# A cross-attention, attention and feed-forward kernel written anew: keys in column quarters on 32-partition groups, half of them turned by VectorE, and ten of the second softmaxes beside the feed forward

## The edit

The kernel is written anew, with the same float32 and float16 arithmetic on TensorE.

- Keys are loaded by column quarters: partition group a (32 partitions) holds 32 keys of each block of 32, of the columns of quarter a. A half (h) of each quarter is a slot of its own; there are three. Rows of a transfer are 256 numbers (1 KB) in place of 512.
- Half 0 of the keys is turned by VectorE, 32x32 blocks, in SBUF; half 1 by TensorE as before. The scores take the columns in that order, and the 257th key is a column of the turned keys.
- Weighted sums are products 32 keys deep on 32x32 blocks of the array, with 256 columns, into four banks, one for each quarter. The exponentials are written four times over so that one transpose puts them on all four groups.
- Six tiles' second softmaxes are spread over tiles 2 to 13 of the attention, ten over tiles 2 to 13 of the feed forward.
- Wq is summed before tile 1. Odd blocks of weight rows are converted by ScalarE and scaled by GpSimd, even ones scaled by VectorE. Both stages share one block of instructions, and there are no loops.

```diff
-            def turn_chunk(i, p, c):
...
-                for h in range(2):
-                    turn(pair_use(i, c // 2), 2 * (c % 2) + h,
-                         [keys[:, block_slot, 2 * h + b, kc, (c % CPB) * P:(c % CPB + 1) * P]
-                          for b in range(2) for kc in range(KC)])
...
-                for n, d in enumerate(PV_ORDER):
-                    wait(pe, pv_emptied, i * DB + (n - 1))
-                    for kc in range(KC):
-                        for b in range(NB):
-                            mm = nc.tensor.matmul(pvb[n % 2][b * Q:(b + 1) * Q, :],
-                                                  probsT[:, kc, b * Q:(b + 1) * Q],
-                                                  keys[:, slot(d, p), b, kc, :],
-                                                  start=(kc == 0), stop=(kc == KC - 1))
...
-                nc.vector.tensor_tensor_reduce(out=junk[:], in0=xn[:], in1=last[:, p, :], scale=1.0,
-                                               scalar=0.0, op0=ALU.mult, op1=ALU.add,
-                                               accum_out=s_last[:, p:p + 1]).then_inc(last_scored, 1)
...
-                nc.vector.scalar_tensor_tensor(xb[:, p, :], last[:, p, :], row[:, 6:7], xa[:, p, :], ALU.mult,
-                                               ALU.add).then_inc(residual_ready, 1)
...
+SELF_PERIODS = {t: (2 * (t - 2), 2 * (t - 2) + 1) for t in range(2, 14)}
+SELF_TILES = {i: tuple(range(24 + 4 * (i - 2), 28 + 4 * (i - 2))) if i < 6 else
+              tuple(range(40 + 3 * (i - 6), 43 + 3 * (i - 6))) for i in range(2, 14)}
+CONVERT_AFTER = {3: (5,), 5: (7,), 7: (9,), 9: (11,), 11: (13,), 14: (15,)}
+SCALE_BESIDE = {5: 8, 7: 10, 9: 12, 13: 14}
...
+            def load_keys(t, h, b):
+                s = slot_of(t, h)
+                for a in (0, 2, 1, 3):
+                    col = a * QD + h * HALF
+                    sp.dma_start(keys[32 * a:32 * a + 32, s, b],
+                                 ctx_kv[t * NB + b, 0:K - 1, col:col + HALF].rearrange("(c k) n -> k c n", k=32)
+                                 ).then_inc(keys_loaded[s][b], 16)
...
+            for t in range(1, NT):
+                sp.wait_ge(pv_filled, 2 * t - 1)
+                load_keys(t, 1, 0)
+                load_keys(t, 1, 1)
+                store_x1(t - 1)
+                load_keys(t, 1, 2)
+                load_keys(t, 1, 3)
+                if t + 1 < NT:
+                    load_last(t + 1)
+                    sp.wait_ge(x1_stored[(t + 1) % 2], 16 * ((t + 1) // 2))
+                    sp.wait_ge(xn2_ready, t)
+                    load_x(t + 1)
+                    sp.wait_ge(pv_filled, 2 * t)
+                    for b in range(NB):
+                        load_keys(t + 1, 0, b)
...
+            def turn_keys(t, b):
+                s = slot_of(t, 1)
+                pe.wait_ge(keys_loaded[s][b], 64 * slot_use(t, 1))
+                for g in range(2):
+                    for k in range(2):
+                        turn(("keys", t, b, g, k),
+                             [keys[:, s, b, 4 * k + j, g * P:(g + 1) * P] for j in range(4)])
...
+            def score(t, g):
+                if g == 0:
+                    pe.wait_ge(bank_copied, EMPTIED[TURN["xn1", t, 3]])
+                    if t >= 1:
+                        pe.wait_ge(last_prob_ready, t)
+                if g < 2:
+                    pe.wait_ge(keysT_ready, 10 * t + 9 + g)
+                else:
+                    pe.wait_ge(bank_copied, EMPTIED[TURN["keys", t, NB - 1, g - 2, 1]])
+                for c in range(NC4):
+                    for b in range(NB):
+                        mm = nc.tensor.matmul(scores[b * Q:(b + 1) * Q, :], xn1T[:, NC4 * g + c, b * Q:(b + 1) * Q],
+                                              ring[:, g % 2, c, b, :], start=(g == 0 and c == 0),
+                                              stop=(g == 3 and c == NC4 - 1))
+                mm.then_inc(group_scored, 1)
...
+            def weigh_keys(t):
+                if t >= 1:
+                    pe.wait_ge(x1_ready, 4 * t)
+                    pe.wait_ge(qkv_read, t)
+                pe.wait_ge(bank_copied, EMPTIED[TURN["probs", t, 2]])
+                for h in range(2):
+                    for k in range(KB + 1):
+                        for a in range(4):
+                            part = slice(32 * a, 32 * a + 32)
+                            for b in range(NB):
+                                moving = (keys[part, slot_of(t, h), b, k] if k < KB else
+                                          klast[part, t % 2, h * HALF:(h + 1) * HALF])
+                                mm = nc.tensor.matmul(pv[a][b * Q:(b + 1) * Q, h * HALF:(h + 1) * HALF],
+                                                      probsT[part, k, b * Q:(b + 1) * Q], moving,
+                                                      start=(k == 0), stop=(k == KB))
+                    mm.then_inc(pv_filled, 1)
...
+            pe.wait_ge(consts_ready, 2)
+            turn_xn1(0)
+            for t in range(NT):
+                score(t, 0)
+                score(t, 1)
+                turn_last(t)
+                turn_keys(t, 0)
+                turn_keys(t, 1)
+                if t >= 1:
+                    turn_xn2(t - 1)
+                turn_keys(t, 2)
+                if t >= 1:
+                    project(t - 1)
+                turn_keys(t, 3)
+                score(t, 2)
+                score(t, 3)
+                if t + 1 < NT:
+                    turn_xn1(t + 1)
+                turn_probs(t)
+                weigh_keys(t)
+
+            turn_rows(0)
+            turn_rows(1)
+            turn_xn2(NT - 1)
+            turn_rows(2)
+            project(NT - 1)
+            turn_rows(3)
+            turn_xn3(0)
...
+            def exp_scores(t):
+                act.wait_ge(least_ready, t + 1)
+                if t >= 1:
+                    act.wait_ge(bank_full, TURN["probs", t - 1, 2] + 1)
+                nc.scalar.activation(probs[:, 0:KB],
+                                     scores[:, 0:K - 1].rearrange("p (k e) -> p k e", e=32).unsqueeze(2)
+                                     .broadcast_to((P, KB, 4, 32)), ACT.Exp, scale=-1.0, bias=row[:, 0:1],
+                                     accum_out=row[:, 1:2]).then_inc(probs_ready, 1)
+                nc.scalar.activation(row[:, 2:3], scores[:, K - 1:K], ACT.Exp, scale=-1.0,
+                                     bias=row[:, 0:1]).then_inc(last_prob_ready, 1)
...
+            def convert_rows(t):
+                rows = row_home[row_slot(t)]
+                act.wait_ge(rows_loaded[row_slot(t)], rows_landed(t))
+                nc.scalar.copy(rows, rows.bitcast(I32)).then_inc(converted, 1)
...
+            def turn_half(t):
...
+                for b in range(NB):
+                    dve.wait_ge(keys_loaded[s][b], 64 * slot_use(t, 0))
+                    source = keys[:, s, b].rearrange("p k (m e) -> p k m e", e=32)
+                    for g in range(2):
+                        nc.vector.transpose(ring[:, g, :, b, 0:K - 1].rearrange("p m (k e) -> p k m e", e=32),
+                                            source[:, :, NC4 * g:NC4 * (g + 1), :]).then_inc(keysT_ready, 1)
...
+            stats1(0)
+            normalise1(0)
+            dve.wait_ge(consts_ready, 3)
+            turn_half(0)
+            for t in range(NT):
+                own = SELF_PERIODS.get(t, ())
+                if t >= 1:
+                    add_weighed(t - 1)
+                if t == 1:
+                    for c in range(4, W_CHUNKS):
+                        sum_heads(c)
+                    turn_half(1)
+                for u in SELF_PERIODS.get(t - 1, ()):
+                    sum_weighted(u)
+                if t >= 2 and own and own[0] % NS == 0:
+                    find_top(own[0] // NS)
+                if t >= 1:
+                    normalise2(t - 1)
+                if t + 1 < NT:
+                    stats1(t + 1)
+                if t >= 1:
+                    if t == 1:
+                        dve.wait_ge(small_loaded, 64)
+                    qkv_out(t - 1)
+                for u in own[:1]:
+                    sum_probs(u)
+                if t == NT - 1:
+                    find_ranges()
+                least(t)
+                if t + 1 < NT:
+                    normalise1(t + 1)
+                finish_probs(t)
+                for u in own[1:]:
+                    sum_probs(u)
+                if t == 0:
+                    for c in range(4):
+                        sum_heads(c)
+                elif t + 1 < NT:
...
+            def prepare_rows(t):
+                if t % 2 == 1:
+                    scale_rows(t)
+                add_least(t)
...
+            for i in range(2, NT):
+                own = SELF_TILES.get(i, ())
+                for u in own[:1]:
+                    product(u)
+                if i + 1 < NT:
+                    add_self(i + 1)
+                for u in own[:1]:
```

(331 more changed lines are left out.)

1213 lines of the change are left out of this document (451 added, 762 removed).

## What the kernel has to compute

```python
x = x + xattn(layernorm(x), ctx)          # softmax(q k^T) k, keys are the values; (64, 257, 2048)
# attn on each token: 32 heads, one shared k and v of 64 numbers
q = einsum('bsD,Ddh->bsdh', x, Wq) + bq   # Wq (2048, 64, 32)
k = einsum('bsD,Dd->bsd', x, Wk) + bk ; v = the same with Wv, bv
scores = einsum('bsdh,bse->bsde', q, k) * 64 ** -0.5       # summed over the heads
o = einsum('bsde,bse->bsd', softmax(scores, -1), v)        # 64x64 softmax per token
x = x + broadcast of o over the 32 heads
w = q3 / 7 * (max - min) + min            # 2048 x 2048, a range for each group of 32
x = x + einsum('bsi,oi->bso', layernorm(x), w) + bias
```

## Where the time went without the edit

| | |
|---|---|
| median of 3 runs | 1607.85 us (1606.19 to 1609.25) |
| span of the profiled execution | 1608.2 us |
| PE busy | 1424.6 us (89%) |
| DVE busy | 814.7 us (51%) |
| POOL busy | 771.9 us (48%) |
| ACT busy | 481.6 us (30%) |
| DMA | 255.50 MB, mean 159 GB/s |

### One profiled run, no edit

One profiled execution on the slowest core, in us unless ns is written; L12 is line 12 of the kernel. 1 busy time (PEld: TensorE's weight loads), 2 busy tenths in 40 slices (PEclk: granted clock), 3 DMA queues, 4 the chain that ended last, 5 costly groups with the idle time before them and its releaser, 6 DMA issues. The chain is left out here.

```text
span 1608.2 us, 25495 instructions
## 1 busy us (share of the span) xinstructions
PE 1424.6 (89%) x9760; PEld 818.9 (51%) x9760; DVE 814.7 (51%) x964; ACT 481.6 (30%) x897; POOL 771.9 (48%) x703
## 2 busy tenths in 40 slices
PE   6653889999999999999657679999999999999998
PEld 4432655666666666655444444444444444444443
DVE  1638477777777777777588764222222221212120
ACT  4330556555556655665322221000000000000000
POOL 1301888888888888888667962111111111011110
PEclk9876999999999999999869789999999999999999
DMA  9966977777777788776442132011111111111100
GB/s 315 296 218 258 301 262 248 268 255 247 247 250 247 273 287 287 261 243 228 144 155 81 65 123 87 30 50 52 52 52 52 52 52 52 52 52 52 53 26 27
DMA packets 89276, 255.50 MB, mean 159 GB/s; under 512 B 8816, under 2 KB 8816, under 8 KB 74768
## 3 DMA queue, kind: packets, MB, share of 16 engines
q1 hardware_dynamic: 86432, 235.96, 42.8%
q0 software_dynamic: 2800, 18.94, 3.2%
HBM read 221.32 MB, written 33.55 MB: 158 GB/s over the span
## 5 line engine op out<-in xcount | busy, mean ns | idle before, releaser
L524 ACT COPY keysT<-bank 128x512 f32<-128x512 f32 x512 | 273.5, 594 | 305.4 <-PE bank L426 305.4
L426 PE MATMUL bank<-ident,keys 128*128 128x128 f32 x2048 | 280.4, 282 | 17.2 <-DMA keys<-ctx 13.2
L1016 PE MATMUL y<-w_low,x_small 128*128 128x512 f16 x768 | 292.1, 380 | 0.0
L426 PEld LDWEIGHTS bank<-ident,keys 128*128 128x128 f32 x2048 | 225.1, 143 | 117.4 <-issue 96.4
L188 POOL TENSOR_TENSOR nf<-mv,consts 128x1 f32<-128x1 f32 x48 | 11.9, 249 | 536.4 <-DVE mv L1088 451.8
L1012 PE MATMUL y<-w_high,x_high 128*128 128x512 f16 x512 | 195.1, 381 | 4.9 <-DVE x_small L1106 3.3
L1048 ACT CAST x_high<-turned 128x512 f16<-128x512 f32 x64 | 33.1, 599 | 551.7 <-PE turned L989 551.7
L1122 DVE TENSOR_TENSOR last<-y,last 128x512 f32<-128x512 f32 x56 | 38.7, 690 | 310.7 <-PE y L1016 310.7
L1014 PE MATMUL y<-w_high,x_low 128*128 128x512 f16 x512 | 194.8, 381 | 0.0
L746 POOL TENSOR_TENSOR prod<-qkv 128x1024 f32<-128x1024 f32 x60 | 153.2, 2553 | 28.7 <-DVE top L600 28.7
L756 POOL TENSOR_TENSOR prod<-prod,qkv 128x1024 f32<-128x1024 f32 x60 | 143.2, 2407 | 36.7 <-DVE den L605 35.0
(11 more groups left out here) (112 smaller groups left out, 1903.2 us busy)
## 6 DMA issues: line engine op xcount, KB each, us to landing
keys<-ctx SPq DMA_DIRECT2D x256, 512.0 KB, 9.9
xa<-x SPq DMA_DIRECT2D x16, 1024.0 KB, 14.4
last<-ctx SPq DMA_DIRECT2D x64, 256.0 KB, 13.9
x_scratch<-xb SPq DMA_DIRECT2D x16, 1024.0 KB, 4.4
last<-x_scratch SPq DMA_DIRECT2D x14, 1024.0 KB, 4.8
out<-last SPq DMA_DIRECT2D x14, 1024.0 KB, 3.9
last<-L_ffn_weight_q SPq DMA_DIRECT2D x12, 1024.0 KB, 5.1
prod<-L_attn_Wq POOLq DMA_DIRECT2D x8, 1024.0 KB, 7.6
```

The costliest lines, as they stand in the source:

```text
L426: mm = nc.tensor.transpose(bank[s][:, j * P:(j + 1) * P], block_in, ident[:])
L524: nc.scalar.copy(target, bank[s][:]).then_inc(bank_emptied[s], 1)
L1016: mm = nc.tensor.matmul(y[bank_of][:], x_small[:, p, c, :], w_low[d][:, c, :], start=False, stop=(c == DC - 1))
```

## On the chip

The kernel now needs 12.7% more time.

The changed kernel takes 1810.72 us (median of 4 runs, 1809.04 to 1812.75) where the kernel before took 1608.55 us in the same comparison: the ratio is 1.127, with a 95% interval of 1.125 to 1.130. It is slower by 202 us, all of it in the attention.

The account below looks back on a forecast made before the run. TensorE was taken to bound the steady attention, at about 42 us a tile after the change. First two tiles 165, other attention 588, first two feed-forward tiles 140, other 14 600, chains 12: 1505 us, range 1445 to 1605.

Parts of the forecast that it names:

- the term for the weighted sums: Attention, each tile: 576 records of 256 columns on 32x32 blocks at 20 ns each, 11.5 us a tile, plus 4.
- Cost of a 32x32 record: Weighted sums in the attention: a weight load adds some 8 ns, and a record is estimated at 20 ns.
- Strongest way to a slower kernel: Weighted sums: 32x32 loads and products do not overlap, 45 ns a record, 57 us a tile, about 1715 us; slower 0.16.
- Transfers of 1 KB rows, 10.4 MB a tile, should just fit: Attention's transfers: 10.4 MB a tile in 1 KB rows should just fit the tile of about 42 us.
- New waits return about 4 us: Attention, each tile: next tile's normalisation before the weighted sums, and the second normalisation needed early, return about 4 us.
- First two tiles, 165 us forecast: Start of the attention: two tiles, waiting for all of Wq and then for keys, end near 165 us.
- First two feed-forward tiles, 140 us forecast: Start of the feed forward: without the last softmaxes, which with POOL's row additions feed TensorE, both tiles take 140 us.
- GpSimd's chains with four slices a tile: Other 14 feed-forward tiles, 43 us each, 600 us: POOL's chains with four slices a tile may add 12 us.

## Looking back

### Why the prediction was wrong

The forecast was 1505 us (1445 to 1605), faster with a chance of 0.83. It came out at 1811 us. The step that failed is the term for the weighted sums, 11.5 us a tile, together with the assumption beside it that the transfers just fit. The main cause is one that the sum had no term for: the change turned 64 weighted-sum records a tile into 576, unrolled, with as many weight loads, and TensorE ran them faster than its instructions arrived, so that they took 19.2 us. With the same number of products in a loop, so that 78 instruction packets were fetched and not 134, they took 11.8 us and the kernel 1684.3 us: 126 of the 202 us that the change lost. The second cause is nearly as large: the key transfers write 32 partitions each, and with the same bytes written to 128 partitions the kernel took 1696.7 us, 114 us less.

- **Cost of a 32x32 record, right.** It was put at 20 ns, from weight loads that started some 8 ns apart; in the loop 576 records took 11.8 us, 20.5 ns each. The arithmetic was not what failed.
- **"Strongest way to a slower kernel", the wrong mechanism.** It was that loads and products on 32x32 blocks do not overlap, at 45 ns a record (a figure that no row gave) and 57 us a tile. The period was 57.6 us, but that is a coincidence: they overlap well, the sums took 19.2 us and not 26, and later waits made up the rest. The mean of 33 ns (19.2 us over 576) is 20.5 ns of work and 13 ns of pauses, which come after every 128 records. The trace had shown how few instructions TensorE used before, about 17 a microsecond (two times 386 records in 44.3 us) against the roughly 98 of these sums, and these few came from a loop; that ratio should have been asked for. The Trainium skill ("Runtime: NRT & Kernel Launch", section on instruction fetch mechanics) says that the sequencer streams 16 KiB blocks of 256 instructions and that the cost is mostly hidden. The runs of 128 records and their loads agree with the block. That the cost is hidden does not hold here: even with hardly any key data moving (a DMA share of 0.12) the sums took 15.4 us where they took 11.8 in the loop.
- **"Transfers of 1 KB rows, 10.4 MB a tile, should just fit", wrong.** The worry was about the rows' length; it is the number of partitions that counted. With rows of 2 KB, still to 32 partitions, the kernel took 1816.4 us. Spread over 128 partitions, the same 1 KB rows moved at 350 to 386 GB/s in place of 235. With the loop alone the transfers were busy for 0.93 of the time at a mean of 210 GB/s, at which 10.4 MB take 49.4 us, the period of that run and more than the 42 us that was forecast. The Trainium skill ("SBUF — State Buffer", section on the DMA port swizzle) states that a transfer to 32 partitions reaches 8 of 16 ports, with an asymptote of 218 GB/s. The trace agrees roughly and stands a little above that figure: with no loads of x among the key transfers, most full slices show 227 to 244 GB/s.
- **Causes overlap.** The loop saves 8.2 us of a 57.6 us period, the spread transfers 7.1, both together 10.2, because both lie in one cycle (weighted sums, load of x, normalise, turn, weighted sums), and because key data also delay instructions: without them the sums shortened from 19.2 to 15.4 us. So 126 and 114 us cannot be added; together they give 177 of 202 us (1633.5 us). Taken away last, the unrolled sums are worth 63 us and the 32 partitions 51. Leaving out the loads of x, which come late in the same cycle, gave 1771.6 us.
- **What neither explains.** With the loop and the 128 partitions together the kernel is still 129 us above the forecast: 75 in the last 14 tiles of the attention, 52 in the first two feed-forward tiles, 13 behind them, less 11 in the first two tiles.
- **"New waits return about 4 us", too small.** With both causes gone the period is 47.4 us, 5.4 above the forecast. In one period read in full, the waits for normalised rows are 5.6 us, and the two turns of 16 transposes behind them run at half clock, 1.8 and 1.6 us more, with 0.9 more in the transposes that follow. The waits were named; their size missed the clock. This remainder was read from the trace and not isolated by a run.
- **First two tiles, 165 us forecast, 189.5 measured.** Keys at 235 GB/s and the stalls are in this term too: with the loop and the 128 partitions together they end at 154.2 us.
- **First two feed-forward tiles, 140 us forecast, 189.2 measured.** This is 17.7 us less than before, where 67 was expected. The forecast saw GpSimd's row additions as what feeds TensorE there, and took the softmaxes away from it. TensorE was busy for 143.6 us of the stretch at a clock of 0.89; of its waits, 26 us are for rows that VectorE splits and 10 for rows that GpSimd adds to. No run isolates this, so why VectorE is late stays open.
- **GpSimd's chains with four slices a tile, +12 us forecast on 600, near.** The other 14 tiles took 625.1 us, 17.9 more than before. The four tiles with four slices took 46.2 to 48.3 us where the kernel before took 43.2, and two of those with three slices took 46 as well.

### What to carry to other kernels

Cutting a product into small blocks that run side by side costs instructions, and the queue that brings them has a rate (here a pause after every 256, at 98 a microsecond): count instructions per microsecond of the new stretch against what the old trace shows, and loop over short bodies where it rises several times. Look at how many partitions each transfer writes before its row length. A kernel with both at fault hides each behind the other, so take them away together as well as singly. What is left here in the attention is waits on short chains, each followed by a stretch at half clock; the run without both causes is still 1.6% slower than the kernel before. It weighs one key block in place of eight, so a kernel that computes all of it in such a loop remains to be built and timed.

### What the runs showed of the hardware

A loop of 32 matmul records and 32 weight loads ran through eight turns with no visible cost at its branch: 11.8 us for 576 records, the rate of the best unrolled runs (184 records in 3.94 us). 32x32 blocks with 256 float32 columns ran 16 products, 32 records, in 0.66 us (11.8 us over 18 groups). And unrolled, such records paused after every 128: with a DMA share of 0.12 the weighted sums of a tile took 3.6 us longer than in the loop, with key data moving to 32 partitions 7.4 us longer, to 128 partitions 5.6 us longer (17.4 us).
